# The token norm's variance sums placed between the sums of mix layer 2's second pair of banks

**Profiler page.** How to read it: one execution, slowest core, us unless ns; L and a number is a source line. 1 busy time by engine, 2 the same in 40 slices (tenths; PEclk the granted TensorE clock), 3 DMA queues, 4 the chain that set the end, 5 groups by cost and what they waited for, 6 DMA issues and landing times.

```text
span 575.9 us, 11816 instructions
## 1 busy us (share of the span) xinstructions
PE 531.2 (92%) x4698; PEld 238.8 (41%) x4698; DVE 426.3 (74%) x731; ACT 365.6 (63%) x639; POOL 143.1 (25%) x156
## 2 busy tenths in 40 slices
PE   6999879899899999999999998885999999999995
PEld 5544434344354354454454442341533333333331
DVE  6559768967977977977986975954268888666665
ACT  2577459659759759749849849957344554555551
POOL 9400301140250150160160160160013323312210
PEclk9999989999999999999999999989599999999998
DMA  3340000000000000000000000000001221221122
GB/s 72 82 96 1 7 16 1 2 22 2 1 22 2 1 22 2 2 22 1 1 1 2 2 1 1 0 1 7 2 1 21 38 38 19 38 33 24 19 38 38
DMA packets 41145, 10.04 MB, mean 17 GB/s; under 512 B 39669, under 2 KB 39837, under 8 KB 41085
## 3 DMA queue, kind: packets, MB, share of 16 engines
q1 hardware_dynamic: 39941, 8.32, 8.0%
q0 software_dynamic: 768, 0.69, 0.6%
q10 hardware_dynamic: 376, 0.21, 0.2%
HBM read 4.62 MB, written 4.59 MB: 16 GB/s over the span
## 4 chain that ended last, share of the span: by engine, by line
PE 57%; DVE 28%; issue 6%; ACT 5%; SPq 2%; DMA 1%; DVEq 0%; POOL 0%; ACTq 0%; POOLq 0%
PE TB L971 9%; PE QB L1202 9%; PE TB L979 5%; PE TB L839 5%; DVE AT L1321 4%; PE QB L979 4%; DVE U L1302 4%; PE QB L894 3%; PE QB L901 3%; PE TB L949 3%; PE QB L874 2%; ACT LF_UT L656 2%; DVE V L1514 2%; DVE NN L1506 2%; DVE IK L1487 2%
## 5 line engine op out<-in xcount | busy, mean ns | idle before, releaser
L839 PE MATMUL TB<-U,w2T 64*64 64x512 f32 x896 | 149.1, 599 | 13.1 <-DVE U L1302 12.6
L551 ACT ACTIVATE U<-TB 128x512 f32<-128x512 f32 x144 | 81.3, 597 | 68.5 <-PE TB L821 68.2
L772 ACT ACTIVATE E<-TB,bn_t 128x512 f32<-128x512 f32 x112 | 70.9, 684 | 69.6 <-PE TB L971 69.6
L1302 DVE TENSOR_SCALAR U<-TB 128x512 f32<-128x512 f32 x112 | 73.0, 683 | 18.2 <-PE TB L821 18.1
L821 PE MATMUL TB<-X,w_in 42*64 42x512 bf16 x512 | 74.3, 381 | 3.9 <-DMA X<-x_parts_by_row 2.7
L971 PE MATMUL TB<-XN,fw 64*64 64x512 f32 x512 | 71.3, 612 | 3.7 <-issue 3.3
L839 PEld LDWEIGHTS TB<-U,w2T 64*64 64x64 f32 x896 | 48.6, 133 | 56.1 <-DVE U L1302 19.7
L874 PE MATMUL QB<-XC_IS,wproj 64*64 64x512 f32 x384 | 61.0, 604 | 2.9 <-ACT LI L665 2.7
L1202 PE MATMUL QB<-E,fwo 64*64 64x512 f32 x224 | 58.0, 590 | 0.8 <-DVE E L1632 0.8
L1202 PE MATMUL QB<-E,fwo_sw 64*64 64x512 f32 x224 | 57.3, 590 | 0.0
L1632 DVE SCALAR_TENSOR_TENSOR E<-QB,t_neg,AT 128x512 f32<-128x512 f32 x54 | 38.0, 746 | 21.8 <-PE QB L979 21.8
(11 more groups left out here) (252 smaller groups left out, 960.7 us busy)
## 6 DMA issues: line engine op xcount, KB each, us to landing
result<-V SPq DMA_DIRECT2D x64, 64.0 KB, 1.8
X<-x_parts_by_row SPq DMA_DIRECT2D x45, 48.0 KB
XN<-in_ffn_v SPq DMA_DIRECT2D x2, 256.0 KB, 4.8
XN<-in_ffn_g SPq DMA_DIRECT2D x2, 256.0 KB, 7.7
x_parts_by_row<-XN SPq DMA_DIRECT2D x3, 112.0 KB, 3.0
fw<-in_ffn_W POOLq DMA_DIRECT2D x2, 128.0 KB, 3.9
XN<-in_x SPq DMA_DIRECT2D x1, 224.0 KB, 2.8
X<-x_parts_by_row ACTq DMA_DIRECT2D x3, 48.0 KB
```

The costliest lines, as they stand in the source:

```text
L551: nc.scalar.activation(U3[:, 2 * j:2 * j + 2, 1:T + 1], rowsof(TB[j][:, :]), ACT.Relu)\
L772: nc.scalar.activation(H1[i % 2][:, k, :], TB[k][:, :], ACT.Relu, bias=bn_t[:, 0, p:p + 1]).then_inc(b["h1"], 1)
L839: pe.matmul(TB[j][half[r ^ (j in SWAPPED[k, late])], :], w2T[half[r], D * r:D * r + D], U3[half[r], 2 * j:2 * j + 2, 2 * down:2 * down + T ...
L1302: nc.vector.tensor_scalar(U3[:, 2 * j:2 * j + 2, 1:T + 1], rowsof(TB[j][:, :]), 0.0, None, ALU.max)\
```

**Timings so far.**

| what | value |
|---|---|
| time, median of 3 runs | 579.11 us (577.56 to 580.06) |
| the profiled execution: time, span | 577.8 us, 575.9 us |
| TensorE matmul busy | 531.2 us (92%) |
| VectorE busy | 426.3 us (74%) |
| ScalarE busy | 365.6 us (63%) |
| mean granted TensorE clock | 0.976 |
| chain that ended last | PE 57%, DVE 28%, issue 6%, ACT 5% |

**Task.**

```python
def _L0_tok_ref(x, W1, b1, W2, b2, W3, b3, W4, b4):      # the mix, T = 8
    a = jnp.einsum('bdl,od->blo', x, W1) + b1
    ...
    for _ in range(T):
        up = jax.nn.relu(a + shift_r(up) @ W2.T + b2)
        down = jax.nn.relu(a + shift_l(down) @ W2.T + b2)
    c = jnp.einsum('bdl,od->blo', x, W3) + b3
    miu = jax.nn.relu(c + (shift_r(up) @ W4.T + b4) + (shift_l(down) @ W4.T + b4))
    return miu

def _layernorm(x, axis=-1, eps=1e-05):                   # the token norm
    m = jnp.mean(x, axis=axis, keepdims=True)
    v = jnp.var(x, axis=axis, keepdims=True)
    return (x - m) / jnp.sqrt(v + eps)

h = _L0_tok_ref(x, ...)                                  # x: (64, 4, 256), 64 features
h = h + _L0_attn_ref(_layernorm(h, axis=-1), ...)        # gates, recurrence over 256 steps, rms norm
h = h + _L0_ffn_ref(_layernorm(h, axis=-1), ...)         # 8 experts, weighted
```

**Change tried.** In turns 2 to 7 the two variance sums no longer stand ahead of layer 2: the first stands ahead of the sum of bank 3 of layer 2, the second ahead of the sum of bank 2. Bank 2 is exchanged in layer 2 as well, so that both sums lie on the tiles that the variance sums don't use. Turns 1 and 8, which have no such layer beside them, and the second pass for wide values stay as they were.

```diff
--- before.py
+++ after.py
@@ -282,7 +282,7 @@
         ahead = {n: sem("ahead_" + n) for n in ("l1_mm", "h1", "l2_mm", "h2")}
 
         SWAPPED = {(k, late): (1, 3) for k in range(1, 8) for late in (False, True)}
-        SWAPPED[3, True] = (1, 2, 3)
+        SWAPPED[2, True] = SWAPPED[3, True] = (1, 2, 3)
         turned = {(j, k, late): sum(j in SWAPPED[i, late] for i in range(1, k)) % 2
                   for j in range(4) for k in range(1, 9) for late in (False, True)}
 
@@ -842,7 +842,7 @@
             def layer(it, k, buf, late, beside=None):
 
                 for p in range(2):
-                    if p == 1 and late and k == 3:
+                    if p == 1 and late and beside:
                         for h, j in enumerate((3, 2)):
                             beside(h)
                             bank_sum(it, k, j, late)
@@ -1020,17 +1020,21 @@
                     ahead_step(5)
                 if mix:
                     layer(it, 1, buf, late)
-                if att:
-                    for h in range(2):
-                        pe.wait_ge(s["sq_out"], 2 * a + h + 1)
-                        if not plain:
-                            after(pe, s["hr_out"], 2 * a + h - 1)
-                        same_half(QB[2 + h], mean_mat, SQ[:, hs(h)], s["var_mm"])
+                def variance(h):
+                    pe.wait_ge(s["sq_out"], 2 * a + h + 1)
+                    if not plain:
+                        after(pe, s["hr_out"], 2 * a + h - 1)
+                    same_half(QB[2 + h], mean_mat, SQ[:, hs(h)], s["var_mm"])
+
+                among_sums = mix and late and not plain
+                if att and not among_sums:
+                    for h in range(2):
+                        variance(h)
                 if last:
                     pe.wait_ge(s["den_sq"], 2 * G - 2)
                     ahead_step(1)
                 if mix:
-                    layer(it, 2, buf, late)
+                    layer(it, 2, buf, late, variance if among_sums else None)
                 if att and plain:
                     project_plain(a, ga)
                 if att and not plain:
```

**Predicted.** The prediction took full TensorE and the variance chain beside it, ending together at the first projection, as the bound; six turns of 1.3 to 1.4 us add about 8 us to 579.1, forecast 586.8 us, range 582 to 591 us.

**Effect.** The edit cost 1.8% of the run time.

| | before | changed |
|---|---|---|
| time, median of 4 runs each | 579.59 us (577.56 to 580.29) | 589.43 us (589.18 to 590.24) |
| the profiled execution: time, span | 577.8 us, 575.9 us | 590.24 us, 588.4 us |
| mean granted TensorE clock in it | 0.976 | 0.971 |

The ratio of the changed kernel to the one before is 1.018, with a 95% interval of 1.015 to 1.021: about 9.8 us slower, between 8.7 and 12.0 us by that interval. The two profiled executions differ by more, 12.5 us of span; of that, 1.75 us stands ahead of turn 2 (its first centering matmul starts at 73.75 us before and at 75.50 us in the changed kernel), where the change does nothing, and TensorE's granted clock in the first 36 us was 1.00 before and 0.95 in the changed kernel.

A forecast was written before the change was run, and what follows sets the result against it.

The forecast's parts named there:

- The chain has no slack: At the first projection in turns 2 to 7: TensorE's work and the variance chain end together; no later gap gives time back.
- The variance starts later: In layer 2: its first pair waits for ScalarE's ReLU and adds 1.1 us, so the variance ends 1.7 us later.
- how much of the delay is left further down the chain: Behind the variance: first projection moves to about 177.9 us, forget gate's exponential by 1.4 us; 1.3 to 1.4 us a turn.
- The TensorE time saved: In layer 2: variance sums and second-pair sums share slots on different tiles, about 0.9 us less TensorE work a turn.
- layer 2 ends about when it did: On TensorE in turns 2 to 7: layer 2 itself ends about when it did before the change.
- The strongest way to the other side: Variance only about 0.8 us later, queues absorb it, 0.9 us saving mostly kept: about 575 us; faster by over 0.5%: 0.08.

**Why the prediction was right, and which terms were off.**

The main cause of the 9.8 us: the token norm's variance sums start and end 1.8 us later in each turn that was changed. Behind them hangs a chain without slack (logarithm, exponential, VectorE's multiplication, first projection, forget gate's exponential, scans), and the whole turn grows with it, from 43.68 to 45.47 us. Six turns of 1.8 us would be 10.8 us, within the 8.7 to 12.0 us that the runs allow. In turns 3 to 7, where the granted clock was the same in both kernels, the growth was 9.0 us in all.

Point by point:

- **The chain has no slack.** The prediction said that TensorE's own work and the variance chain reach the first projection at the same moment, and that the chain behind it has no gap to give time back. That held in three sizes. Moved by 1.80 us at the last variance sum's end, the turn grew by 1.79; moved by 1.09 us (only the second variance sum moved), it grew by 1.08 and the kernel took 585.90 us; not moved (the variance sums between the sums of layer 2's first pair of banks), the turn stayed at 43.66 us and the kernel took 578.82 us against 579.50 us for the kernel before, run beside it.
- **The variance starts later.** It was forecast to start 1.7 us later: layer 2's first pair comes first, after a wait for ScalarE's ReLU that the variance sums used to cover. It is 1.8 us: layer 2 starts 3.68 us into the turn where the variance had started at 3.01, and the pair with its inputs takes 1.13 us more. With both variance sums put at that late place one after the other, not between bank sums and with bank 2 not exchanged, the kernel took 590.05 us. With only bank 2 exchanged and no sum moved it took 579.35 us.
- **The step that was mis-sized: how much of the delay is left further down the chain.** The prediction had the variance 1.7 us late, but the first projection only 1.5 us (176.36 to 177.9) and the forget gate's exponential only 1.4 us, as ScalarE's exponentials and two ReLUs had to come first; it then counted 1.3 to 1.4 us a turn. No row gives these losses on the way. In the changed kernel the first projection moved by 1.74 us and the gate's exponential by 1.80 us, and the exponential was released by the projection, after 0.47 us of idle time on ScalarE, so ScalarE's queue didn't set it; 0.33 us of such idle time stood there already before. The forecast's own 1.7 us, passed on whole in six turns, would have made about 589.3 us by estimate; 586.8 us was forecast and 589.43 us came.
- **The TensorE time saved was overstated.** The prediction estimated 0.9 us less work a turn. In the kernel before, variance sums and layer 2 together took 4.04 us from the first variance sum to the end of the last inputs. With the variance sums between the sums of the first pair they took 3.66 us, so 0.38 us less. In the changed kernel they took 3.46 us (178.52 to 181.98), 0.58 us less, but layer 2 started 0.67 us later than the variance had before, so it ended 7.14 us into the turn against 7.05; that layer 2 ends about when it did was right. The kernel before had already run a part of this side by side, without being told to: its trace has the first record of a bank sum at 173.36 us, while the last variance record starts at 173.77. Next to none of this reached the time: in the changed kernel TensorE then stood idle for 1.49 us ahead of the projection, and with the sums between those of the first pair for 0.16 us.
- **The strongest way to the other side** was that the variance ends only 0.8 us later, queues absorb that, and the saved TensorE time counts. None of the three happened: the variance ended 1.80 us later, all of it reached the next turn, and where the delay was avoided and the sharing kept, the time didn't fall beyond its interval.

The Trainium skill, in "TensorEngine Tiling (Array Packing)", section "Key Properties", says that different tiles can run matmuls in parallel. The traces agree: in the changed kernel the four start times of the variance sums' records, 0.43 us apart (179.65 to 180.94), are as far apart as they were before (172.48 to 173.77), with a bank sum's records on the other two tiles beside each.

**What to carry to other kernels.**

Filling idle tiles of the array gave no time here, because TensorE was not what the next projection waited for; TensorE's busy share of 92% didn't say so. Before work is moved into a later gap to share it, ask who waits for its result: here 1.9 us of variance sums feed a logarithm, an exponential and a multiplication on two other engines before TensorE can project, and each microsecond of their delay lengthened the turn by one. If two pieces are to share the array, leave the urgent one in its place and bring the other to it: done that way, it cost nothing here, and gained nothing that the runs can tell.

**What the runs showed of the hardware.**

In these traces some matmuls start ahead of matmuls that precede them in the program and take other tiles, so it doesn't hold for the starts on TensorE that an engine works strictly in its program's order, as the description of the kernel before has it. In the kernel before, both variance sums stand ahead of all of layer 2 in the program, and both use the same two tiles of the array. Timeline of TensorE, kernel before:

```profile
172.91 1.02 PE L901 MATMUL QB<-SQ,mean_mat 64*64 64x512 f32 x4
173.36 0.65 PE L839 MATMUL TB<-U,w2T 64*64 64x512 f32 x2
173.77 0.59 PE L901 MATMUL QB<-SQ,mean_mat 64*64 64x512 f32 x2
...
176.14 0.38 PE L821 MATMUL TB<-X,w_in 42*64 42x512 bf16 x2
```

A bank sum's records start at 173.36 us, 0.41 us ahead of the last variance records. They can only be those of bank 1, on the other two tiles, if each tile runs one matmul at a time; the trace doesn't name the bank. A second case is the kernel in which only bank 2 was exchanged: its first projection starts at 178.37 us and layer 2's last inputs, which precede it in the program and lie on the other tiles, at 178.49 us. The Trainium skill, in "TensorE: Matmul & The Clock Gate", section "The mechanism", says that matmuls keep program order in start and end; here the starts differ from it, and whether the ends do can't be told, since the profile models them. The second row above also suggests why placing the variance sums between the sums of the first pair saved TensorE only 0.38 us: a part of the sharing was there already.
